# VectorE's queue in the attention loop ordered by a table of slots

**Trace summary.** The page is one execution under the profiler, slowest core; times in us unless marked ns, Lnnn a source line. Parts: engine busy times, 40 slices in busy tenths (PEclk is TensorE's granted clock), DMA queues, the critical chain, the costliest instruction groups (busy, mean ns, idle before and its releaser), DMA issues.

```text
span 378.6 us, 7019 instructions
## 1 busy us (share of the span) xinstructions
PE 322.3 (85%) x2241; PEld 215.3 (57%) x2241; DVE 255.2 (67%) x573; ACT 211.7 (56%) x362; POOL 197.5 (52%) x217
## 2 busy tenths in 40 slices
PE   3698979888997997979879689899899999999850
PEld 2365545555654654545546344665478888888430
DVE  1069798989979979987899776454234444444287
ACT  2425879598787795884766867210045555454300
POOL 3323766547565665482444588727426655666400
PEclk9999999999999999998899779879999999999995
DMA  7203644434640633516512222218445544542196
GB/s 213 88 1 141 198 177 169 156 84 155 223 166 15 214 140 119 153 67 203 199 46 113 111 91 74 90 45 307 141 143 156 163 146 145 151 148 78 37 371 258
DMA packets 37314, 53.87 MB, mean 142 GB/s; under 512 B 7450, under 2 KB 30109, under 8 KB 35232
## 3 DMA queue, kind: packets, MB, share of 16 engines
q1 hardware_dynamic: 33488, 44.77, 35.7%
q0 software_dynamic: 3792, 8.66, 6.7%
HBM read 40.16 MB, written 15.21 MB: 146 GB/s over the span
## 4 chain that ended last, share of the span: by engine, by line
PE 53%; DVE 25%; issue 11%; POOL 4%; ACT 4%; DMA 2%; SPq 1%; DVEq 0%; POOLq 0%; ACTq 0%
PE ps L1218 15%; PE ps L694 11%; DVE neg_max L951 8%; PE ps L715 6%; PE ps L1336 5%; PE ps L1251 4%; PE ps L1363 3%; POOL sorted_rows L532 3%; PE ps L683 3%; DVE o_norm L969 2%; PE ps L1212 2%; DVE w_gu L630 2%; DVE x L599 2%; PE ps L706 1%; DVE z L940 1%
## 5 line engine op out<-in xcount | busy, mean ns | idle before, releaser
L951 DVE TENSOR_REDUCE neg_max<-ps 128x4 f32<-128x1024 f32 x64 | 77.5, 1213 | 26.7 <-PE ps L1363 13.8
L1113 ACT ACTIVATE z<-ps 128x1024 f32<-128x1024 f32 x60 | 61.3, 1022 | 36.9 <-PE ps L1336 35.6
L878 POOL TENSOR_TENSOR z<-z,all_max 128x1024 f32<-128x1024 f32 x22 | 53.9, 2449 | 43.2 <-ACT z L1113 43.1
L1336 PE MATMUL ps<-q_t,k_head 32*128 32x256 f32 x448 | 65.1, 409 | 6.7 <-ACT z L1113 4.3
L572 POOL DMA_INDIRECT y_dram<-xn,ids x47 | 46.2, 984 | 39.8 <-issue 28.9
L1122 ACT ACTIVATE z<-z 128x1024 f32<-128x1024 f32 x60 | 63.1, 1051 | 5.6 <-POOL z L878 3.1
L1363 PE MATMUL ps<-k_head,q_t 32*128 32x512 f32 x224 | 64.9, 656 | 0.0
L1336 PEld LDWEIGHTS ps<-q_t,k_head 32*128 32x128 f32 x448 | 39.3, 188 | 28.3 <-issue 15.1
L940 DVE TENSOR_TENSOR z<-z,all_max 128x1024 f32<-128x1024 f32 x38 | 49.4, 1299 | 0.3 <-ACT z L1113 0.3
L694 PE MATMUL ps<-w_gu,xn_t 128*128 x188 | 48.4, 380 | 0.0
L582 DVE TENSOR_TENSOR k_t<-ps,k_t 128x128 f32<-128x128 f32 x47 | 13.7, 292 | 45.5 <-ACT k_t L649 45.5
(11 more groups left out here) (141 smaller groups left out, 541.0 us busy)
## 6 DMA issues: line engine op xcount, KB each, us to landing
all_max<-max_dram SPq DMA_DIRECT2D x16, 1024.0 KB, 4.7
ctx_t<-sorted_rows SPq DMA_DIRECT2D x47, 136.0 KB, 2.3
w_gu<-y_dram SPq DMA_DIRECT2D x8, 512.0 KB, 7.3
sorted_rows<-clear_tile SPq DMA_DIRECT2D x17, 136.0 KB
x<-in_x SPq DMA_DIRECT2D x8, 256.0 KB, 5.2
ctx_t<-in_ctx_t SPq DMA_DIRECT2D x8, 256.0 KB, 5.4
w_gu<-in_gate SPq DMA_DIRECT2D x4, 512.0 KB, 6.3
w_gu<-in_up SPq DMA_DIRECT2D x4, 512.0 KB, 7.5
```

Source lines behind the costliest of these rows:

```text
L878: nc.gpsimd.tensor_tensor(z_tile(b, u, kt), z_tile(b, u, kt), all_max[:, u // 2, u % 2, :], ALU.add).then_inc(less_max_done[1], 1)
L951: nc.vector.tensor_reduce(neg_max[:, g, 8 * hp:8 * hp + 8].rearrange("p (j t) -> p j t", t=ST)[:, :, t], src.rearrange("p r (m k) -> p (r ...
L1113: nc.scalar.activation(z_tile(b, u, kt), ps_slot[SLOT_AT["t", b, i] % SCORE_SLOTS].rearrange("p r n -> p (r n)"), ACT.Abs).then_inc(abs_do ...
L1336: last = nc.tensor.matmul(dst[:, r, m * S:m * S + S], k_head[at, b % QK, m, g, kt * P:kt * P + P], q_t[at, b % QK, g, :], start=True, stop ...
```

**Starting point.**

| | us |
|---|---|
| median of 3 runs | 383.45 (381.49 to 384.42) |
| the profiled execution | 380.44 |
| its span | 378.6 |
| busy: PE / DVE / ACT / POOL | 322.3 / 255.2 / 211.7 / 197.5 |
| PE / DVE / ACT / POOL busy in 90 to 120 us | 25.21 / 27.57 / 23.39 / 17.94 |

**Reference program.**

```python
def _L0_xattn_ref(query, key, value, Wq, bq, Wk, bk, Wv, bv, Wo, bo):
    ...
    Qf = jnp.fft.fft(Q, axis=-1)
    Kf = jnp.fft.fft(K, axis=-1)
    scores = jnp.abs(jnp.einsum('bhsd,bhtd->bhst', Qf, Kf)) / np.sqrt(HEAD_DIM).astype(np.float32)
    w = jax.nn.softmax(scores, axis=-1)
    out = jnp.einsum('bhst,bhtd->bhsd', w, V)
    out = out.transpose(0, 2, 1, 3).reshape(query.shape[0], query.shape[1], EMBED)
    return out @ Wo.T + bo

def _moe_forward(x, router_w, router_bias, up_proj, gate_proj, down_proj, sh_gate, sh_up, sh_down):
    ...
    logits = flat @ router_w.T
    topk_scores, topk_idx = jax.lax.top_k(logits + router_bias, TOPK)
    topk_scores = jax.nn.softmax(topk_scores, axis=-1)
    ...
    hidden = jax.nn.silu(gate_all) * up_all
    down_all = jnp.einsum('nke,ked->nkd', hidden, down_proj)
    out = jnp.einsum('nk,nkd->nd', combine, down_all)
    sh_hidden = jax.nn.silu(flat @ sh_gate.T) * (flat @ sh_up.T)
    out = out + sh_hidden @ sh_down.T
    return out.reshape(Bb, Tt, D)

x = x + _L0_xattn_ref(_layernorm(x, axis=-1), ctx_1024, ctx_1024, ...)
x = x + _L0_ffn_ref(_layernorm(x, axis=-1), ...)
return x
```

**Patch.** DVE's queue in a batch is written by a table with one entry per slot, instead of by conditions. In every slot the maximum is still first. The products of a slot are read at that slot's end, where before they were read at the next slot's start, ahead of its maximum: the same place in the queue but for three things that stood between. Normalising the heads of batch b-1 (`heads`) comes in slot 1 behind the read of o3, and no longer in slot 2 behind `less_max`. The search for the largest logits (`search`) comes in slot 3 behind the read of o0, and no longer in slot 2. The input statistics come in slot 5 behind the reads of o1 and f_out0, and no longer in slot 4 ahead of the read of p_v0. In slot 7 the read of o2 comes ahead of `less_max`. The queues of the other engines stay as they are.

```diff
--- before.py
+++ after.py
@@ -78,6 +78,9 @@
 LAST_UNITS = [("g0", 3), ("g1", 3), ("g2", 3), ("g3", 3), ("d0", 3), ("d1", 3)]
 
 DOWN_BEHIND = 3
+
+
+DVE_ORDER = [("sub",), ("reads", "heads"), ("sub",), ("reads", "search"), ("sub", "reads"), ("reads",), ("sub", "reads"), ("o2", "sub", "f_router")]
 DVE_USES = ("rank", "visits", "g2", "g3", "d0", "d1", "f_out0", "f_out1", "f_router", "bias", "p_v0", "p_v1", "o0", "o1", "o2", "o3")
 LESS_MAX_POOL = (1, 3, 5)
 LAST_LESS_MAX_POOL = (1,)
@@ -1065,24 +1068,24 @@
             strict_order, largest, choose, place = route[0:4]
             for b in range(-1, B - 1):
                 for i in range(PAIR_SLOTS):
-                    if i == 0:
-                        misc_reads(b - 1, PAIR_SLOTS - 1)
-                    else:
-                        misc_reads(b, i - 1)
                     take_max(b + 1, FIRST_ORDER[i] if b < 0 else i)
                     if i % 4 == 3:
                         turn_max(b + 1, i // 4)
-                    if b >= 0 and i not in LESS_MAX_POOL:
-                        less_max(b, i)
-                    if i == 2 and b > 0:
-                        normalise_heads(b - 1)
-                    if i == 4 and b + 3 < B:
+                    for what in DVE_ORDER[i]:
+                        if what == "sub" and b >= 0 and i not in LESS_MAX_POOL:
+                            less_max(b, i)
+                        elif what == "reads":
+                            misc_reads(b, i)
+                        elif what == "heads" and b > 0:
+                            normalise_heads(b - 1)
+                        elif what == "search" and b >= 3:
+                            largest((b - 3) * ST, (b - 2) * ST)
+                        elif (what, b) in misc_at(b, i) or (what, b - 2) in misc_at(b, i):
+                            misc_read_of(what, b if what == "o2" else b - 2)
+                    if i == 5 and b + 3 < B:
                         stats_1(b + 3)
                     if (b, i) == (2, 4):
                         strict_order()
-                    if b >= 3 and i == 2:
-                        largest((b - 3) * ST, (b - 2) * ST)
-            misc_reads(B - 2, PAIR_SLOTS - 1)
             largest((B - 4) * ST, SEGMENTS[1][0])
             choose(0)
             less_max(B - 1, FIRST_ORDER[0])
```

**After the run.** The edit cost 4.4% of the run time.

| | before | after |
|---|---|---|
| median, us | 382.69 (381.49 to 384.42, with a later run) | 399.27 (398.43 to 401.36) |
| span of the profiled execution, us | 378.6 | 397.6 |
| ratio after to before | | 1.0438, 95% interval 1.0377 to 1.0498 |

The kernel is 4.4% slower. The lines of code moved down by three, so L1125 is L1122 of before.

What follows compares the result with a forecast made beforehand. The prediction placed the effect in seven batches from about 30 to 205 us, with PE and DVE both over 85% busy. Its terms, +1.5 - 1.5 - 4 = -4 us, nearly all kept to the end, gave 380 us, range 373.5 to 386.5.

Steps and rivals of the forecast that it cites:

- PE's transposes wait for the read of o0 in slot 4: Slot 4: f_h and p_x transposes waited 10.1 us in five batches, up to 2.2 at once, for DVE to read o0.
- DVE can win its idle time of 1.5 to 2 us per batch, 11 us in all: DVE's queue: head normalising fills idle time, search goes behind the o0 read; at best about 11 us, most expected given back.
- The sum: Whole kernel: +1.5 for batch 0, -1.5 for batches 2 to 4, -4 for batches 5 and 6, giving -4 us.
- The statistics come later through POOL to the exponential: Slot 5, batches 2 to 4: earlier slots win 2 to 3 us against later statistics; exponential some 0.5 us per batch earlier.
- the 2.4 us that were taken: DVE's queue: input statistics come about 2.4 us later, behind another maximum and two bank reads.
- Batch 0 loses about 1.5 us, batch 1 is level: First two batches: batch 0, with no heads and no search, loses about 1.5 us; batch 1 neither wins nor loses.
- The strongest way to the other side: Batches 0 to 4: statistics one whole slot late, exponential holds back o2 and next batch 1.5 us each; 388 us.
- Batches 5 and 6, without input statistics, win 2 us each: Last two batches: no input statistics there to come late, so each wins 2 us.

**Why the prediction was wrong.**

The main cause: the change put the statistics of the input of batch b+3 behind another maximum and three bank reads (p_v0, o1, f_out0) in DVE's queue, POOL's queue has the coefficients that need them ahead of its subtraction of slot 5, and so that subtraction, ACT's exponential and PE's product of the third group of heads (o2) all waited for coefficients that none of the three uses. In the profile after, the exponential waited 4.6 us and PE 4.0 us in batch 2, and batches 0 to 4 together lost 20.6 us, of which 1.6 came back behind them (spans of 378.6 and 397.6 us). With the statistics alone put back the kernel took 379.5 us (ratio to before 0.9919, 0.984 to 0.9997); with the statistics alone moved in the kernel before it took 404.2 us; with DVE's queue as changed but POOL's coefficients behind the subtraction it took 375.5 us, against 379.8 for the kernel before on that chip, by the ratio no difference (0.9988, 0.9933 to 1.0044).

Point by point, where the length of a batch is the time from the exponential of slot 5 in one batch to that in the next:

- *PE's transposes wait for the read of o0 in slot 4, and moving heads and search takes this away.* Right in direction. PE's waits there fell from 10.1 us to 0.9 us, but with the statistics put back, where the new stall cannot hide them, they were 3.1 us. The 10.1 us fell into four batches, not five: 8.1 were in slot 4, and 2.0 in slot 0, behind the read of o2.
- *DVE can win its idle time of 1.5 to 2 us per batch, 11 us in all.* As a bound it held, but a third of it or less was there to win. With the statistics back in slot 4, DVE's idle time ahead of its maxima did fall, from 7.4 to 2.1 us in 100 us, but the multiplication of the heads went from 1.15 to 2.32 us at its new place beside POOL's subtraction of slot 1. A batch took 25.04 us instead of 25.16 in the mean of batches 0 to 4, and 25.4 instead of 26.0 from 2 to 4. The sum had taken 2.2 us for the whole normalising, as measured at its old place.
- *The statistics come later through POOL to the exponential, but in batches 2 to 4 the earlier slots win 2 to 3 us against that, so the exponential comes 0.5 us per batch earlier.* This is the step that failed. It came 5.4 us per batch later. The move itself was a little larger than the 2.4 us that were taken, as the read of p_v0 was left out: in batch 3 they began 1.1 us behind the start of DVE's subtraction of slot 4 before, and 3.9 us behind it after, so 2.8 us later. And the gain in the earlier slots cannot be set against it, for it moves the absolute value of slot 5 forward too, and only the distance between that and the statistics counts: with the statistics alone moved, and heads and search at their old places, the exponential waited 4.6 us in batches 1 to 4, just as with all of the change. Before, the statistics ended 0.6 us ahead of the absolute value; after, 3.0 us behind it. POOL's coefficients then took 2.4 us instead of 1.5, and the subtraction began 5.5 us behind its data, not 1.0. The other engines ran out of work: the exponential waited 4.6 us and PE 4.0 us.
- *Batch 0 loses about 1.5 us, batch 1 is level.* Batch 0 did come 1.5 us later, but that it fits is luck: its exponential waited 2.7 us longer (4.3 instead of 1.6), and the kernel after had come to this batch 1.2 us earlier. Batch 1 took 4.2 us more, not none.
- *The sum had no term for TensorE's clock.* Behind each such stall in batches 2 and 3 the granted clock was 0.50 for 8.4 us. With four projections of no use put into the gap it stayed at 1.00, the kernel took 390.7 us, and a batch from 2 to 4 took 28.1 instead of 31.4 us. So about 3.3 of the 5.4 us are estimated to be the clock, and 2.1 the wait itself.
- *The strongest way to the other side: the exponential holds back o2 and the next batch by 1.5 us each, 388 us.* The mechanism was the one that ruled. Its size was off, 5.4 us per batch in batches 2 to 4; by the estimate above the clock is most of the difference.
- *Batches 5 and 6, without input statistics, win 2 us each.* Mis-sized: from batch 4 to batch 5 the exponentials of slot 5 lie 25.9 us apart instead of 27.0, 1.1 us won; batch 6 then lost 2.9 us (26.9 instead of 24.1), and 3.4 us came back from there to the end.

The profile before had the warning, which the prediction read without drawing this from it: the exponential of slot 5 waited for POOL in four of the five batches with input statistics, so these had next to no slack, while POOL itself sat idle 15.6 us in four batches waiting for them.

Of TensorE's clock, the Trainium skill ("TensorE: Matmul & The Clock Gate", "What's actually happening") says that it has two levels, 2.4 GHz when busy and 1.2 GHz when idle, and that recent activity picks one. The traces agree: 0.50 is the lower level, it came behind a stall of 4 us and did not come when the stall was filled.

**What to carry to other kernels.**

When work moves back in one engine's queue, look at who consumes it, and at what stands behind the consumer in that engine's queue: an early wait for something needed late blocks all that follows. Compare the moved result with the other input of the blocked work, not with absolute time, for all that gets faster arrives at the wait sooner. And a PE stall such as the one of 4 us here is to be priced with the slow stretch behind it.

**What the runs showed of the hardware.**

A DVE instruction with two operands in SBUF and a POOL instruction hold each other up, and the later one looks as if it waited until the other has ended. The first two lines are of DVE and POOL in the kernel with the statistics put back; the multiplication, 0.69 us where it began ahead of POOL's subtraction, here begins behind it and ends 0.55 us after it. The transpose that follows it, with one operand in SBUF, took 0.71 us each time in all six profiles, beside POOL's subtraction as well (it began at 115.83 in the kernel before, POOL's at 115.21):

```profile
106.95 2.42 DVE L972 TENSOR_TENSOR o_norm<-o_blocks,inv_sum 128x512 f32<-128x512 f32 x1
```

```profile
106.46 2.36 POOL L881 TENSOR_TENSOR z<-z,all_max 128x1024 f32<-128x1024 f32 x1 [3.43 <-ACT z L1116]
```

The other way about, in the kernel after: POOL's product of two columns takes 0.20 us as a rule and 1.08 us where DVE's subtraction, 1.22 us long, began just ahead of it, and both end within 0.05 us of each other:

```profile
105.86 1.22 DVE L943 TENSOR_TENSOR z<-z,all_max 128x1024 f32<-128x1024 f32 x1
```

```profile
106.04 1.08 POOL L843 TENSOR_TENSOR ln_var<-ln_mv,ln_rstd 128x2 f32<-128x2 f32 x1
```

The Trainium skill ("SBUF — State Buffer", "Who interferes with whom") calls the pair of ports that the two share an exclusive lock; these lines agree, though no run here took the overlap alone away.
